# Inverse roots of the norms moved from POOL's power to ACT's logarithm and exponential

### Which function is being tuned?

```python
def block1(x):                       # x = _layernorm(input)
    xn = x * rsqrt(mean(x * x) + 1e-6) * g
    x_s, z = split(xn @ W_in.T)
    xc = silu(causal_conv(x_s, conv_w) + conv_b)          # 4 taps
    B_coef, C_coef, log_dt = split(xc @ W_x.T)            # 16, 16, 1
    dt = softplus(log_dt @ W_dt.T + b_dt)
    h = exp(dt * A) * h + dt * B_coef * xc                # scan over 1024 tokens, 16 states
    y = (sum_s(h * C_coef) + xc * D) * silu(z)
    return x + y @ W_out.T
def block2(x):                       # x = _layernorm(...)
    xm = mix(x)                                           # 3 neighbours
    idx = argmax(tanh(xm @ Wo1 + bo1) @ Wo2 + bo2)        # one of 9 paths
    f = (xm @ W1[idx] + b1[idx]) @ W2[idx] + b2[idx]
    return _layernorm(x + f) * gamma + beta
x = x + _layernorm(block1(_layernorm(x)))
x = x + _layernorm(block2(_layernorm(x)))
```

### What was edited?

ACT forms every root of the eight steps as exp(-0.5 ln(variance + eps)), the negated mean, and, tile by tile, their product. In the plan the roots move from POOL's lists to ACT's, each directly ahead of the piece that uses it. The roots of the tail stay on POOL. The automatic table loads of ACT are replaced by loads written by hand at the start of a piece: the set MAIN serves logarithm and exponential, TANH tanh and exponential.

```diff
+            loaded = [""]
+            def tables(name):
+                serves = {MAIN: (MAIN, TANH), TANH: (TANH,), SILU: (SILU,), SOFTPLUS: (SOFTPLUS,), ROOTS: (MAIN,)}[name]
+                if loaded[0] not in serves:
+                    nc.scalar.preload_act_table_set(serves[0])
+                    loaded[0] = serves[0]
+            tables(ROOTS)
             act.wait_ge(s["front_loaded"], 16 * N_FRONT)
...
+            def root(sem_mv, sem_rs, sem_used, i):
+                def piece_(n, par):
+                    dst = roots[:, n % 4, 0, :] if i == 0 else rs[:, i, :]
+                    wait(act, sem_mv, n)
+                    wait(act, sem_rs, n - 1)
+                    wait(act, sem_used, n - 1)
...
+                    tables(ROOTS)
+                    nc.scalar.activation(lv[:, i, :], mv[:, i, :, 1], ACT.Ln, bias=eps[:, 0:1])
+                    if i == 0:
+                        nc.scalar.activation(lv[:, NORMS, :], mv[:, i, :, 1], ACT.Ln, bias=eps[:, 1:2],
+                                                    scale=1.0 + EPS_RMS)
+                    nc.scalar.activation(nm[:, i, :], mv[:, i, :, 0], ACT.Copy, scale=-1.0).then_inc(s[sem_rs], 1)
+                    wait(act, sem_rs, n, 1)
+                    if i == 0:
+                        nc.scalar.activation(roots[:, n % 4, 1, :], lv[:, NORMS, :], ACT.Exp, scale=-0.5)
+                    nc.scalar.activation(dst, lv[:, i, :], ACT.Exp, scale=-0.5)\
+                        .then_inc(s[sem_rs], 1)
+                    wait(act, sem_rs, n, 2)
+                    for t in range(NT):
+                        last = nc.scalar.activation(nb[:, i, t:t + 1], nm[:, i, t:t + 1], ACT.Copy, scale=dst[:, t:t + 1])
+                    last.then_inc(s[sem_rs], 1)
+                return piece_
...
             "act": [
-                ["c2_ohT", "c2_n4"],
+                ["c2_ohT", "c2_grs", "c2_n4"],
                 [],
-                ["zx1", "mask_0", "a_norm"],
+                ["zx1", "mask_0", "a_rstd", "a_norm"],
                 ["silu_x", "silu_z"],
-                ["mask_1", "c1_n"],
+                ["mask_1", "c1_rs", "c1_n"],
...
-                ["c1_xf"],
+                ["c1_xrs", "c1_xf"],
                 ["c1_xfT", "dt_act"],
                 ["c2_xm"],
-                ["c2_n3"],
+                ["c2_rs", "c2_n3"],
                 ["c2_tanh", "w1_0"],
...
             def silu_x(n, par):
+                tables(SILU)
                 wait(act, "a_zxc", n)
...
             def dt_act(n, par):
+                tables(SOFTPLUS)
                 wait(act, "a_ld", n)
...
             def c2_tanh(n, par):
+                tables(TANH)
...
             def decays(n, par, u):
+                tables(MAIN)
...
             def t_tanh(j):
+                tables(TANH)
```

More of the change, by code:

```diff
@@ L50 @@
 PE_LAG = 2
+MAIN = "natural_log_exp_and_others"
+TANH = "exp_and_others"
+SILU = "silu_and_others"
+SOFTPLUS = "softplus_and_others"
+ROOTS = "roots"
 def build(nc, x, g, W_in, W_out, conv_w, conv_b, W_x, W_dt, b_dt, A_log, D, mixk, W1, b1, W2, b2,
@@ L105, in build @@
         xa = sb("xa", [128, 2, NT, DM])
-        vv = sb("vv", [128, 2, NT])
         roots = sb("roots", [128, 4, 2, NT])
@@ L140, in build @@
         ve = sb("ve", [128, NORMS, NT])
+        lv = sb("lv", [128, NORMS + 1, NT])
+        eps = sb("eps", [128, 2])
         rs = sb("rs", [128, NORMS, NT])
@@ L270, in build @@
                 [],
-                ["c2_grs"],
                 [],
-                ["a_rstd"],
+                [],
+                [],
                 ["c2_out"],
-                ["c1_rs", "hm_0"],
+                ["hm_0"],
                 [],
@@ L278, in build @@
                 ["rem1", "hm_2"],
-                ["c1_xrs"],
+                [],
                 ["S"],
                 [],
-                ["c2_rs"],
+                [],
                 ["dx"],
@@ L308, in build @@
             "pe": """a_tr@0 out_and_x zx0a@0 zx0b@0 zx1a@0 zx1b@0 first_ld:0 first_ld:1 wx@0 zx2@0 first_b:0 first_b:1 zx3@0 a_tr@1""",
-            "act": """first_norm winT:0 a_xT@0 a_norm@1 first_silu:0 first_silu:1 dt_act@0 decays:0 hi@0 decays:1 mid@0 silu_z@0
+            "act": """a_rstd@0 first_norm winT:0 a_xT@0 a_rstd@1 a_norm@1 first_silu:0 first_silu:1 dt_act@0 decays:0 hi@0 decays:1 mid@0 silu_z@0
                 a_xT@1""",
@@ L312, in build @@
                 first_dx:1""",
-            "pool": "a_rstd@0 a_rstd@1 rem1@0 S@0",
+            "pool": "rem1@0 S@0",
             "sync": "c_store@0 c_load0@0 c_load1@0 c_load2@0",
@@ L320, in build @@
                    ""],
-            "act": ["w1_1@4", "c2_xm@5 c1_xs@6", "w1_2@4", "c2_ohT@4 c2_n4@3 c2_tanh@5", "", "mask_0@4", "mask_1@4 mask_2@4",
-                    "c1_n@6 w1_0@5", "w1_1@5 c2_ohT@5", "w1_2@5", "", "c1_xf@6", "c1_xfT@6 mask_0@5",
-                    "mask_1@5 mask_2@5 c2_n3@4", "", ""],
+            "act": ["w1_1@4", "c2_xm@5 c1_xs@6", "w1_2@4", "c2_ohT@4 c2_grs@3 c2_n4@3 c2_tanh@5", "", "mask_0@4", "mask_1@4 mask_2@4",
+                    "c1_rs@6 c1_n@6 w1_0@5", "w1_1@5 c2_ohT@5", "w1_2@5", "", "c1_xrs@6 c1_xf@6", "c1_xfT@6 mask_0@5",
+                    "mask_1@5 mask_2@5 c2_rs@4 c2_n3@4", "", ""],
             "dve": ["", "c2_gstats@3 c2_oh@4", "gate@6", "", "", "c1_rr@6", "c2_oh@5", "", "", "c1_xstats@6", "", "",
                     "c2_zstats@4", "", "", ""],
-            "pool": ["", "c2_grs@3", "", "", "c2_out@3", "c1_rs@6 hm_0@4", "hm_1@4", "c1_x1@6", "hm_2@4", "c1_xrs@6", "", "",
-                     "c2_rs@4 hm_0@5", "", "", ""],
+            "pool": ["", "", "", "", "c2_out@3", "hm_0@4", "hm_1@4", "c1_x1@6", "hm_2@4", "", "", "",
+                     "hm_0@5", "", "", ""],
             "sync": ["", "c_load3@7", "", "c_load4@7", "c2_out@3", "c_load5@7", "", "c_load6@7", "", "c_load7@7", "", "",
@@ L567, in _ @@
             pool.wait_ge(s["vec_const"], 1)
[L569 to L582, removed]
             def rem1_(n, par):
@@ L657, in unit @@
                 last.then_inc(s["prod_ready"], 1)
-            pieces = {"a_rstd": a_rstd, "rem1": rem1_, "S": S_, "dx": dx_,
-                      "c1_rs": root("c1_mv", "c1_rs", "c1_n", 1), "c1_x1": c1_x1, "c1_xrs": root("c1_xmv", "c1_xrs", "c1_xf", 2),
+            pieces = {"rem1": rem1_, "S": S_, "dx": dx_,
+                      "c1_x1": c1_x1,
                       "c2_rs": root("c2_mv", "c2_rs", "c2_n3", 3), "c2_gb": c2_gb, "c2_grs": root("c2_gmv", "c2_grs", "c2_n4", 4),
@@ L683, in _ @@
             act.dma_start(cw[:, :, :], conv_w.rearrange("(h p) k -> p h k", p=128)).then_inc(s["win_loaded"], 16)
+            loaded = [""]
[5 more added lines that the diff above has]
+            tables(ROOTS)
             act.wait_ge(s["front_loaded"], 16 * N_FRONT)
             nc.scalar.activation(aexp[:, :, :], alog[:, :, :], ACT.Exp).then_inc(s["aexp_ready"], 1)
+            act.wait_ge(s["vec_const"], 1)
+            def root(sem_mv, sem_rs, sem_used, i):
[5 more added lines that the diff above has]
+                    if i == 0:
+                        if n == 1:
+                            act.wait_ge(s["first_xr"], 1)
+                        wait(act, "c1_xs", n - 4)
+                    tables(ROOTS)
[5 more added lines that the diff above has]
+                    wait(act, sem_rs, n, 1)
+                    if i == 0:
+                        nc.scalar.activation(roots[:, n % 4, 1, :], lv[:, NORMS, :], ACT.Exp, scale=-0.5)
[6 more added lines that the diff above has]
+                return piece_
             def winT_copy(k):
@@ L860, in unit @@
                     decays(m, m % 2, v)
-            pieces = {"a_xT": a_xT, "zx0": zx(0), "zx1": zx(1), "silu_x": silu_x, "silu_z": silu_z, "hi": hi, "coef": coef_, "mask_0": masks(0), "mask_1": masks(1), "mask_2": masks(2),
+            pieces = {"a_rstd": root("a_mv", "a_rstd", "a_xr", 0), "c1_rs": root("c1_mv", "c1_rs", "c1_n", 1),
+                      "c1_xrs": root("c1_xmv", "c1_xrs", "c1_xf", 2), "c2_rs": root("c2_mv", "c2_rs", "c2_n3", 3),
+                      "c2_grs": root("c2_gmv", "c2_grs", "c2_n4", 4),
+                      "a_xT": a_xT, "zx0": zx(0), "zx1": zx(1), "silu_x": silu_x, "silu_z": silu_z, "hi": hi, "coef": coef_, "mask_0": masks(0), "mask_1": masks(1), "mask_2": masks(2),
                       "mid": mid, "dt_act": dt_act, "a_norm": a_norm, "c1_xs": c1_xs, "c1_n": c1_n,
@@ L965, in _ @@
                 nc.vector.memset(first[:, :, p:p + 1], float(PATHS - p))
+            nc.vector.memset(eps[:, 0:1], EPS_LN)
+            nc.vector.memset(eps[:, 1:2], EPS_LN * EPS_RMS)
             nc.vector.memset(mhalf[:, :, :], -0.5).then_inc(s["vec_const"], 1)
```

### Where does the old version spend its time?

How to read it: one execution, slowest core, us unless ns; L and a number is a source line. 1 busy time by engine, 2 the same in 40 slices (tenths; PEclk the granted TensorE clock), 3 DMA queues, 4 the chain that set the end, 5 groups by cost and what they waited for, 6 DMA issues and landing times.

```text
span 577.4 us, 6481 instructions
## 1 busy us (share of the span) xinstructions
PE 498.6 (86%) x1555; PEld 240.2 (42%) x1555; DVE 546.2 (95%) x1004; ACT 375.4 (65%) x663; POOL 470.0 (81%) x446
## 2 busy tenths in 40 slices
PE   4889679867887999889997999989997999888892
PEld 3334224323343445354443545354444544344661
DVE  6599999999999999989999999999999999999686
ACT  2977763778458655947677846957676756561573
POOL 6187886798689968799898999899898997978543
PEclk9989999999999999979999999989997999799997
DMA  4251231123212322122221131212222222100001
GB/s 98 56 188 53 99 119 70 42 75 110 74 73 75 105 78 67 43 73 76 74 92 56 59 111 49 84 67 91 74 91 75 64 97 68 65 1 0 20 18 38
DMA packets 27589, 41.43 MB, mean 72 GB/s; under 512 B 5718, under 2 KB 19232, under 8 KB 27552
## 3 DMA queue, kind: packets, MB, share of 16 engines
q1 hardware_dynamic: 26752, 40.75, 21.5%
q10 hardware_dynamic: 800, 0.27, 0.2%
HBM read 38.65 MB, written 2.36 MB: 71 GB/s over the span
## 4 chain that ended last, share of the span: by engine, by line
PE 38%; DVE 20%; issue 17%; ACT 14%; POOL 8%; DMA 1%; DVEq 0%; ACTq 0%; POOLq 0%
PE y_ps L1470 14%; DVE h L1120 11%; PE w_ps L1337 7%; ACT decay L854 5%; DVE bu_ps L1112 4%; POOL prod L654 3%; PE w_ps L1402 2%; PE w_ps L1423 2%; PE w_ps L1451 2%; PE b_ps L1461 2%; POOL hm L641 2%; PE y_ps L1395 1%; DVE st L1026 1%; ACT L854 1%; PE w_ps L1379 1%
## 5 line engine op out<-in xcount | busy, mean ns | idle before, releaser
L654 POOL TENSOR_TENSOR prod<-h,csb 128x1024 f32<-128x1024 f32 x128 | 301.6, 2358 | 45.0 <-issue 29.3
L1470 PE MATMUL y_ps<-prod,ident 128*128 128x512 f32 x512 | 248.4, 611 | 2.1 <-DVE yg L1057 1.1
L854 ACT ACTIVATE decay<-dt,nega 128x512 f32<-128x512 f32 x256 | 168.1, 715 | 9.1 <-DVE h L1120 8.8
L1470 PEld LDWEIGHTS y_ps<-prod,ident 128*128 128x128 f32 x512 | 100.6, 197 | 90.2 <-issue 82.5
L1112 DVE TENSOR_TENSOR bu_ps<-b_ps,dx 128x512 f32<-128x512 f32 x128 | 86.5, 676 | 2.7 <-PE b_ps L1461 2.1
L1112 DVE TENSOR_TENSOR b_ps<-b_ps,dx 128x512 f32<-128x512 f32 x128 | 88.0, 688 | 0.3 <-POOL dx L598 0.3
L1120 DVE TENSOR_TENSOR_SCAN h<-decay,carry,bu_ps 128x512 f32<-128x512 f32 x64 | 81.3, 1271 | 0.0
L1120 DVE TENSOR_TENSOR_SCAN h<-decay,carry,b_ps 128x512 f32<-128x512 f32 x64 | 80.3, 1254 | 0.0
L1120 DVE TENSOR_TENSOR_SCAN h<-decay,bu_ps 128x512 f32<-128x512 f32 x64 | 77.4, 1210 | 0.1
L1461 PE MATMUL b_ps<-S,sel 99*128 99x512 bf16 x126 | 50.1, 398 | 30.6 <-DVE h L1120 29.0
L1120 DVE TENSOR_TENSOR_SCAN h<-decay,b_ps 128x512 f32<-128x512 f32 x64 | 76.4, 1194 | 0.0
(11 more groups left out here) (222 smaller groups left out, 672.2 us busy)
## 6 DMA issues: line engine op xcount, KB each, us to landing
csb<-c_rows SPq DMA_DIRECT2D x64, 512.0 KB, 3.6
xa<-in_L_attn_x_dram SPq DMA_DIRECT2D x8, 256.0 KB, 5.0
xres<-in_L_attn_x_dram SPq DMA_DIRECT2D x8, 256.0 KB, 4.7
out_dram<-ob SPq DMA_DIRECT2D x6, 256.0 KB, 2.5
out_dram<-ob SPq DMA_DIRECT2D x4, 128.0 KB, 1.8
win_n<-in_L_attn_W_in_dram ACTq DMA_DIRECT2D x1, 256.0 KB, 4.2
c_rows<-coef SPq DMA_DIRECT2D x8, 32.0 KB, 1.6
w<-in_L_ffn_W_dram SPq DMA_DIRECT2D x3, 48.0 KB
```

Of the source, the lines that this page charges most:

```text
L654: last = nc.gpsimd.tensor_tensor(prod[:, u % RING, :, :], h[:, u % RING, :, :], cbc, ALU.mult)
L854: nc.scalar.activation(decay[:, place, i, :], dt[:, par, i, :], ACT.Exp, scale=nega[:, i, u:u + 1]).then_inc(s["decay_ready"], 1)
L1470: last = nc.tensor.matmul(y_ps[i][:, :], ident[:, :], prod[:, u % RING, i, :], start=(u == 0), stop=(u == NS - 1))
```

### What were the times without the change?

| what | before |
|---|---|
| runs | 582.81, 582.58, 579.87 us; median 582.58 us |
| profiled execution | 579.15 us, span 577.4 us |
| DVE busy | 546.2 us (95%) |
| PE busy | 498.6 us (86%) |
| POOL busy | 470.0 us (81%) |
| ACT busy | 375.4 us (65%) |

### What happened to the run time?

Run time went up by 4.9%.

The changed kernel took 609.37 us (median of 4 runs, 606.67 to 614.39) against 581.25 us of the kernel before: ratio 1.0493, 95% interval 1.0411 to 1.0575. It is slower by 28 us.

A forecast was written before the change was run, and what follows sets the result against it. The vector engine was taken to set the pace, busy 64.42 of 66.00 us in a mid-run chunk; gains of 4 us in chunks and 2 us in the head, less 1 us in the tail, give 5 us: 582.6 to 577.5 us, range 570 to 585.

The forecast's parts named there:

- ACT comes to about 57 of 66 us ... So I expect ACT to carry it.: In a mid-run chunk: ACT, at 47.43 us, gains 7 us of roots and 2.6 us of table loads, with room left.
- The strongest way to slower: Every chunk: in-order ACT delivers decays late; one exposed table load in each of eight chunks, 10 us, 592 us; slower's chance 0.17.
- The vector engine's idle time comes back ... 4 us.: Four fullest chunks: about 1 us of vector-engine idle time back in each, from products and masks POOL delivers earlier.
- the forecast 1.7: POOL's lists: each root taken away saves some 1.7 us, at least 8.5 us a chunk with five roots.
- A chunk makes six table loads: ACT, each chunk: the logarithm's own table set makes six loads of four, two more at 1.28 us, 2.6 us.
- a gain of 2 us: Head, vector engine idle 12 of 48 us: first root gets shorter, two table loads run while ACT waits anyway.
- The tail, forecast at 1 us: Tail: one more table load ahead of its first tanh, a loss of 1 us.
- the forecast 1.4: ACT: a root as seven or more short instructions, priced by a one-column copy at 0.19 us, about 1.4 us.

### Why was the prediction wrong?

The prediction was 577.5 us, a gain of 5 us; measured were 609.4 us, a loss of 28 us.

**The step that failed: "ACT comes to about 57 of 66 us ... So I expect ACT to carry it."** An average over a chunk was taken for slack at every place of ACT's list. The cause of the loss is place, not amount: the roots of a and of c1 stand on ACT between the second half of the convolution and the normalized rows of c1, in a stretch in which ACT had no idle time, and delay these rows by 3.4 us in four of six chunks, where x1, the residual that POOL forms from them, had 0.15 to 2.7 us to spare before the vector engine took its statistics. With only these two roots put back on POOL, and every added table load kept, the kernel took 591.4 us, 18.0 us less than the changed one. With only these two roots on ACT (an identity standing for the logarithm), the other three on POOL and no added table load, the kernel took 596.5 us against 579.6 us, and the vector engine waited 11.3 us for x1. With all added loads and all roots on POOL it took 584.8 us against 581.0 us. Between the end of the first chunk's scan and that of the seventh ACT was busy for 278 us with the two roots alone and 280 us with the loads alone; the two roots lost 14.4 us there and the loads 0.1 us. Of the changed kernel's 28 us, 609.4 - 584.8 = 24.6 us go when all roots leave ACT. Why the other three roots cost 6.6 us beside the loads (591.4 against 584.8 us), and without the loads nothing on top of the two, was not followed up.

**How the delay reaches the vector engine.** By two ways. The first is x1 itself: the vector engine waits 12.4 us for it in the changed kernel, none before. The second is b, a part of the scan's input, which TensorE hands over late: 9.4 us in eight waits, 2.1 in three before. The root of a delays zs, the SiLU of z, too, and TensorE, which needs the bank that z lay in, stands still until then. Its waits for zs before and after (us in total, times, longest):

```profile
PE w_ps L1432 <- ACT zs L770: 2.8, 3, 0.9
```

```profile
PE w_ps L1471 <- ACT zs L802: 9.7, 3, 4.2
```

TensorE in order of time in the kernel after:

```profile
311.53 0.63 PE L1471 MATMUL w_ps<-ohT,spread 9*99 9x512 bf16 x1 [2.76 <-ACT zs L802]
...
312.50 3.62 PE L1509 MATMUL y_ps<-prod,ident 128*128 128x512 f32 x4
315.91 2.84 PE L1398 MATMUL w_ps<-xc,wxT 128*99 128x512 f32 x4
```

The wait of 2.76 us is 1.84 us longer than the 0.92 us of the kernel before, which is the root of a (1.83 us). Behind it TensorE runs at a lower clock: each of the two groups below takes 1.88 us in the kernel before. Three of the eight late b follow such waits (2.55 us) and the longest, 3.42 us, the c1 rows of the last chunk. With the vector engine's statistics of x1 moved one unit later the first way was closed, but the wait for b grew to 21.0 us, and the kernel still took 602.8 us. Around 319 us of the changed kernel x1 and b came late together (318.02 + 1.27 = 319.29 us and 319.42 us), so that closing one way opened little.

POOL, which works in order, stands before x1 while ACT is late: 31.8 us over the span against 10.3 us before. What is behind x1 in its list is late as well, such as hm, the masked hidden layer of the second block. POOL in order of time in the kernel after:

```profile
318.02 1.27 POOL L610 TENSOR_TENSOR x<-n,xres 128x512 f32<-128x512 f32 x1 [6.62 <-ACT n L737]
319.25 1.27 POOL L632 TENSOR_TENSOR hm<-hsb,msb 99x512 f32<-99x512 f32 x1
```

The mask that hm needs was there at 315.0 us (ACT's copy, 314.43 + 0.57); hm began at 319.25 us. The Trainium skill says in "Perfetto Trace Analysis", section "Tensor Engine Instruction", that ACT, the vector engine and GpSimd are strict first-in first-out; the trace agrees, by the 4.2 us for which hm was ready and did not run. This weighed little: TensorE waited 10.4 us for hm in all, 12.5 before, and one late b (1.29 us) follows such a wait.

**"The strongest way to slower" named a wrong mechanism.** It had the vector engine wait for late decays, at 592 us. It waited for decays 0.3 us in the whole run: two units of lead covered them. What had too little lead was the stretch from the convolution to x1.

**"The vector engine's idle time comes back ... 4 us."** The saving on POOL is real: 58.8 us less busy for 31 roots, 1.9 us each for the forecast 1.7. It bought nothing, since POOL spent it waiting; the vector engine's idle time rose by 26.3 us.

**"A chunk makes six table loads": it makes seven.** The load by hand ahead of softplus names a set that does not hold softplus, and the automatic load follows at once. ACT in order of time:

```profile
333.64 1.28 ACT L681 ACT_TABLE_LOAD   x1
334.93 1.28 ACT L830 ACT_TABLE_LOAD   x1
336.23 1.44 ACT L830 ACTIVATE dt<-w_ps,bdt,wdt 128x512 f32<-128x512 f32 x2
```

Without the first of the two, 8 in the run, the kernel took 602.4 us, 7.0 less. In the head, where a gain of 2 us was forecast, this load stands before the first scan: the head lost 2.5 us, and with it taken out 0.5 us (91.9 us to the gate that ends the first chunk's scan, against 91.4).

**What was added up in parts.** Alone, the loads lost 0.75% and the five roots 2.6%; together 4.9%. From the first chunk's scan end to the seventh's the loads cost 0.1 us beside POOL's roots and 5.3 us beside ACT's. So prices measured one by one were too low for both. That the first delay uses up the slack of the next is the likely reason; TensorE's lower clock with both was not separated from it. The tail, forecast at 1 us, lost 4.2 us, and 2.0 us with the loads alone; the other 2.2 us were not followed up.

**What was nearly right.** A root on ACT took 1.54 us for the forecast 1.4; that of a, which is two in one, 1.83 us. The row that priced it, 194 ns, was a copy with a constant scale; the four closing products read their scale from memory and took 283 ns each. The Trainium skill, "ScalarE: Activation LUTs", section "What ACT_TABLE_LOAD costs", gives 93 ns for each such operand; the trace agrees, with 283 against 191 ns for the negated mean, the same copy with a constant.

### What carries over to other kernels?

Before work goes to an engine with time to spare, read that engine in order of time around the place where it is to stand: if it has no idle time there and its next result has a consumer that works in order, the added time goes through as soon as it exceeds that consumer's slack (here 0.15 to 2.7 us, by the chunk). An average share of busy time says nothing on this; two kernels with ACT equally busy lost 14.4 and 0.1 us. After loading tables by hand, count the loads in the trace, as two in a row betray a wrong set.

### What did the runs show of the hardware?

A table load held ACT for 1.28 us and no more: at 346.35 us a load began and at 347.64 us the next instruction, 1.29 us later, and the decay before it had ended at 345.01 + 1.32 = 346.33 us. The Trainium skill, "ScalarE: Activation LUTs", section "What ACT_TABLE_LOAD costs", counts about 2.66 us for a switch with its drain; here 1.3 us were measured, and the measurement decides.

TensorE's clock fell after a wait. The kernel after, in stretches of 4 us; behind each stretch stand its length and the busy us of PE, PEld, DVE, ACT and POOL (with the number of instructions), then the granted clock, DMA's share and GB/s:

```profile
307.00:311.00 4.00, 1.77 (x5) 0.46 (x3) 4.00 (x5) 3.97 (x6) 3.08 (x3) 1.00 0.00 1
311.00:315.00 4.00, 3.47 (x5) 1.48 (x6) 3.45 (x5) 3.97 (x7) 0.40 (x2) 0.50 0.00 0
315.00:319.00 4.00, 4.00 (x7) 1.26 (x5) 1.33 (x2) 3.90 (x14) 0.98 (x1) 0.65 0.00 0
```

After 2.2 idle microseconds of four the granted clock was 0.50, the lower of the two levels (1.2 GHz), and then 0.65. At the same place of the kernel with the later statistics two groups of four matmuls took 3.62 and 2.94 us for 1.88 each before, 2.8 us together, and the vector engine waited 3.23 us for the b behind them. Over the span the clock was 0.932 against 0.965 before, and TensorE's busy time rose by 16.7 us for the same 1555 matmuls. The clock is not the main cause: with five roots on ACT (an identity for the logarithm) and no added load, the stretch from the first chunk's scan end to the seventh's had the clock and TensorE time of the kernel before (0.97, 350.04 us for 349.52) and still lost 11.0 us. With the roots of a and c1 alone that stretch had 0.94 and 357.35 us and lost 14.4 us. How much the clock adds in the changed kernel, which has 0.94 there, was not separated.
